# A GRU, attention, convolution and mixture-of-experts block on one core: two buffer sets for the rotated products, other orders in the first and last attention groups, and a reordered beginning

## The chip, the cores and the metric
The kernel runs as one program on one core of one Trainium2 chip. The metric is the device time of one execution in microseconds; lower is better. The kernel before takes 391.72 us, the median of three runs (391.29 to 392.5).

## The reference
Input `x` is 32 sequences of 32 steps of 256 channels, float32. Cut to what matters:
```python
# 1. GRU over the 32 steps, starting from cond (32 x 256); all states are kept
r = sigmoid(i_r + h_r); z = sigmoid(i_z + h_z)
n = tanh(i_n + r * h_n)
h = (1.0 - z) * n + z * h
# 2. attention over the states: 32 heads of 64, rotary positions, causal
q = rope(states @ Wq.T); k = rope(states @ Wk.T); v = states @ Wv.T
x = x + softmax(mask(q @ k.T / 8)) @ v @ Wo.T + bo
# rope: q * cos + rotate_half(q) * sin
# 3. causal depthwise convolution of x with cond as the filter, plus bias
y = conv(x, cond[:, None, :]) + b
# 4. 8 experts of width 128, the best 2 per token
x = x + sum(top2_weight * (silu(y @ w1) * (y @ w2)) @ w3)
```

## The kernel before
All five engines run hand-written programs of their own, and semaphores tie them together. What follows another is set by the order of the code on each engine and by the waits; there is no planner.

**Beginning.** SP's queue (SyncE) loads the bias, the GRU's input weights `wih`, the state weights `whh` (gates R, then N and Z together) and the inputs from step 4 on (`X_FIRST`). ScalarE's queue loads the start state `h0` and the first four steps of inputs. TensorE writes zero products (`keep_clock`, 20 in all, `WARM`), then sums the bias. ScalarE prepares `x_now`, the scaled inputs of a step, copies the bias from PSUM, seeds the gates, and halves the state weights of R and N into `whh_half` (L815). Then the recurrence starts: two steps per turn of a loop, 16 turns. In every step TensorE adds products of inputs (L470) and of the state (L477), ScalarE takes the tanh and VectorE updates and transposes the state. GpSimd splits the states into a high and a low fp16 part (`hs_hi`, `hs_lo`); all large products are three fp16 products of such parts (L459 to L461). In turns 3 to 13 ScalarE and GpSimd also split the first weights, which arrive in `arena` from `w_first` in two loads; the second is waited for ahead of turn 9 (`A_SPLIT_2`).

**Attention.** The 32 heads are worked in 8 groups of 4, and the 32 sequences in two halves. For a group g and each half and each of k and q (`pair` 0 and 1) there is one rotation: TensorE projects into PSUM (`project_qk`), VectorE (`rotate`) multiplies the projection with the sines (L1095) and the cosines (L1096) into `prods`, SP swaps the halves of the heads of the sine products with four DMAs (`swap`, L404, into `swapped`), and GpSimd adds the two (`add_products`, L1407) into `k_s` or `q_s`. ScalarE spreads k into `k_bd` (`spread_k`, L872), TensorE scores (`score`, L594). The softmax goes VectorE (`softmax_front`, L1106 to L1110), ScalarE (`exponent`, L895), VectorE (`softmax_back`, L1114 to L1124), ScalarE (`spread_p`, L912). TensorE multiplies with the values (`attend`, L609 and L618; the values come from `project_v` and ScalarE's `take_v`, L905), ScalarE and VectorE split the result into `o_hi` (`head_o`, L900) and `o_lo` (`tail_o`, L1133), and TensorE projects it back (`project_o`).

`prods` and `swapped` have one buffer for k and one for q; both halves use them in turn. Thus a rotation waits until GpSimd has added the one before it in its buffer:
```python
                if isinstance(j, int) and j == 0:
                    if n >= 2:
                        dve.wait_ge(qk_rotated, n - 1)
                else:
                    dve.wait_ge(qk_rotated, j * 4 + (n - 1))
```
Each group's work overlaps the next one's. The loop of groups 0 to 5 is the steady part; the code ahead of it and `last_groups` fill and empty it. The weights of later groups are loaded and split as the groups go on (`split_all` on GpSimd, L1412 and L1414).

**End.** The residual and the convolution follow. Its filter is laid into `conv_bd`, whose two halves GpSimd clears at the beginning (L1377), from `conv_w`, which lies in `xT` (`split_conv`, `spread_conv`). Then the experts run in four quarters.

## Time and profile before
| | us |
|---|---|
| median of 3 runs | 391.72 |
| the profiled execution | 392.04 |
| its span | 389.8 |
| first state product | 10.33 |
| first rotation starts | 86.44 |
| period of a steady attention group | 26.24 |
| first product of the last `project_o` | 305.66 |

The span is what the profiler saw from the first to the last instruction; 2.24 us of the execution's time lie around it. Busy times per engine over the span: TensorE 359.5, VectorE 306.2, ScalarE 228.6, GpSimd 199.2. A row of the profile names the engine, the line of the kernel, the operation, what it writes and reads, and the idle time before it with what ended it. PE is TensorE, PEld its weight loads, DVE VectorE, ACT ScalarE, POOL GpSimd, SPq SP's queue. PEclk is the granted clock of TensorE as a share of 2.4 GHz; 0.50 is its level of 1.2 GHz.

### The profile page before, as it was taken

The numbers are of one execution on the slowest core, as the hardware profiler recorded it, in microseconds if no ns is written. First come the engines' busy times: TensorE is split into PE (matmuls) and PEld (weight loads), VectorE is DVE, ScalarE is ACT, GpSimd is POOL, SyncE is SP. The second block draws the span as 40 slices with busy tenths as digits, with TensorE's granted clock in tenths as the row PEclk, the third lists the DMA queues.
The fourth block names the chain that finished last, engine by engine and source line by source line (L and its number), as shares of the span: only waits on it lengthen the run. The fifth ranks groups of instructions, "written<-read, shape, count | busy, mean of one in ns | idle before, by whom it ended". The sixth has DMA issues, their size and how long they took to land.

```text
span 389.8 us, 19022 instructions
## 1 busy us (share of the span) xinstructions
PE 359.5 (92%) x8005; PEld 256.7 (66%) x8005; DVE 306.2 (79%) x716; ACT 228.6 (59%) x507; POOL 199.2 (51%) x171
## 2 busy tenths in 40 slices
PE   7899998997978999999999999999959999999995
PEld 3788887862545465565664654756646589888884
DVE  2577777776588979979969889799674797988886
ACT  4568888763258656667475576575756645344442
POOL 9545777754443747947678488479566000000000
PEclk9999999999898999999999999999988999999999
DMA  7492000015543264254452652542672100000000
GB/s 274 156 389 80 0 0 0 0 54 119 112 97 77 58 192 110 81 141 101 144 125 56 193 121 83 138 108 71 143 165 40 17 3 3 2 27 28 0 27 27
DMA packets 20742, 34.72 MB, mean 89 GB/s; under 512 B 11376, under 2 KB 12912, under 8 KB 20464
## 3 DMA queue, kind: packets, MB, share of 16 engines
q1 hardware_dynamic: 20304, 34.26, 32.0%
q8 instruction: 15, 0.25, 0.3%
q10 hardware_dynamic: 416, 0.16, 0.2%
q14 instruction: 7, 0.06, 0.0%
HBM read 15.54 MB, written 1.05 MB: 43 GB/s over the span
## 4 chain that ended last, share of the span: by engine, by line
PE 58%; DVE 15%; DMA 8%; POOL 6%; SPq 4%; issue 4%; ACT 3%; DVEq 0%; ACTq 0%; POOLq 0%
PE ps_qk L459 7%; PE ps_qk L461 7%; PE ps_qk L460 7%; DMA w_gru<-arena 6%; POOL arena L1407 5%; PE ps_s L477 5%; SPq L404 4%; PE ps_o L459 4%; PE ps_o L461 4%; PE ps_o L460 4%; PE ps_o L477 4%; DVE arena L1095 3%; PE ps_s L459 3%; PE ps_s L460 3%; PE ps_s L461 3%
## 5 line engine op out<-in xcount | busy, mean ns | idle before, releaser
L1407 POOL TENSOR_TENSOR arena<-arena,w_gru 128x1024 f32<-128x1024 f32 x32 | 75.4, 2356 | 64.9 <-DMA w_gru<-arena 59.9
L1095 DVE TENSOR_TENSOR arena<-ps_qk,tab 128x1024 f32<-128x1024 f32 x32 | 38.8, 1214 | 28.4 <-PE ps_qk L461 17.2
L459 PE MATMUL ps_qk<-hs_hi,w_lo 128*128 128x512 f16 (+2 forms) x132 | 50.2, 383 | 3.1 <-DVE arena L1096 2.7
L912 ACT COPY p_bd<-turned 32x512 f32<-32x512 f32 x64 | 39.4, 615 | 20.4 <-DVE turned L1124 19.8
L461 PE MATMUL ps_qk<-hs_hi,w_hi 128*128 128x512 f16 (+2 forms) x132 | 50.2, 383 | 0.0
L460 PE MATMUL ps_qk<-hs_lo,w_hi 128*128 128x512 f16 (+2 forms) x132 | 50.0, 381 | 0.0
L872 ACT COPY k_bd<-arena 64x1024 f32<-64x1024 f32 x32 | 33.3, 1042 | 26.1 <-POOL arena L1407 25.9
L1096 DVE TENSOR_TENSOR arena<-ps_qk,tab 128x1024 f32<-128x1024 f32 x32 | 38.8, 1213 | 0.0
L459 PE MATMUL ps_o<-w_hi,hs_lo 128*128 128x256 f16 x128 | 35.7, 279 | 1.3 <-ACT v_s L905 1.1
L460 PE MATMUL ps_o<-w_lo,hs_hi 128*128 128x256 f16 x128 | 35.6, 279 | 0.0
L461 PE MATMUL ps_o<-w_hi,hs_hi 128*128 128x256 f16 x128 | 35.6, 278 | 0.0
L459 PE MATMUL ps_s<-o_hi,w_lo 128*128 (+1 forms) x128 | 34.9, 273 | 0.3 <-DVE arena L1296 0.3
L905 ACT COPY v_s<-ps_o 128x512 f32<-128x512 f32 x32 | 18.5, 587 | 28.3 <-PE ps_o L461 28.3
L461 PE MATMUL ps_s<-o_hi,w_hi 128*128 (+1 forms) x128 | 34.9, 273 | 0.0
L460 PE MATMUL ps_s<-o_lo,w_hi 128*128 (+1 forms) x128 | 34.9, 273 | 0.0
L594 PE MATMUL ps_s<-k_bd,arena 128*32 128x64 f32 x1024 | 18.6, 227 | 7.6 <-POOL arena L1407 7.0
L459 PEld LDWEIGHTS ps_qk<-hs_hi,w_lo 128*128 128x128 f16 x132 | 13.1, 99 | 18.5 <-DVE arena L1096 3.2
L459 PE MATMUL ps_qk<-o_hi,w_lo 128*128 128x512 f16 x64 | 24.3, 380 | 0.9 <-DVE o_lo L1133 0.9
L1005 ACT CAST k_bd<-arena 128x256 f16<-128x256 f32 x32 | 13.0, 405 | 20.2 <-DVE arena L1296 20.1
L594 PEld LDWEIGHTS ps_s<-k_bd,arena 128*32 128x32 f32 x1024 | 16.0, 114 | 12.9 <-issue 6.2
L460 PE MATMUL ps_qk<-o_lo,w_hi 128*128 128x512 f16 x64 | 24.3, 379 | 0.0
L461 PE MATMUL ps_qk<-o_hi,w_hi 128*128 128x512 f16 x64 | 24.3, 379 | 0.0
(177 smaller groups left out, 983.9 us busy)
## 6 DMA issues: line engine op xcount, KB each, us to landing
w_gru<-arena SPq DMA_DIRECT2D x128, 128.0 KB, 2.4
raw_qk<-w_qk_dram SPq DMA_DIRECT2D x6, 512.0 KB, 3.2
arena<-w_first_dram SPq DMA_DIRECT2D x1, 2520.0 KB, 10.1
arena<-w_first_dram SPq DMA_DIRECT2D x1, 2100.0 KB, 14.7
raw_v<-w_v_dram SPq DMA_DIRECT2D x7, 256.0 KB, 2.7
raw_o<-w_o_dram SPq DMA_DIRECT2D x7, 256.0 KB, 2.8
w_gru<-w_conv_dram SPq DMA_DIRECT2D x2, 512.0 KB, 3.2
conv_bd<-xT SPq DMA_DIRECT2D x8, 128.0 KB, 2.8
```

What stands on the lines that cost most here:

```text
L404: sp.dma_start(swapped[into:into + HALF, pair, :], prods[of:of + HALF, pair, 1, :])\
L459: pe.matmul(ps, a_lo, b_hi, start=first, stop=False)
L460: pe.matmul(ps, a_hi, b_lo, start=False, stop=False)
L461: return pe.matmul(ps, a_hi, b_hi, start=False, stop=last)
L477: mm = pe.matmul(bank[BATCH * c:BATCH * (c + 1), cols], rows[:, k, :], w[:, k, c, :], start=False, stop=last and k == KC - 1, skip_group_c ...
L594: mm = pe.matmul(ps_s[STEPS * b:STEPS * (b + 1), half, at:at + PAIR], q_s[:, hp, seq, :], k_bd[:, hp, seq, :, :], start=True, stop=True, s ...
L872: last = nc.scalar.copy(k_bd[rows, :, half * BH:(half + 1) * BH, e, :], k_s[rows, :, half * BH:(half + 1) * BH, :])
L905: nc.scalar.copy(v_s[:, 2 * n:2 * n + 2, :], ps_o[:, n % 2, :]).then_inc(v_ready, 1)
L912: last = nc.scalar.copy(p_bd[part, half, :, STEPS * (b % 2):STEPS * (b % 2 + 1)], turned[part, half, :, :])
L1095: nc.vector.tensor_tensor(into[:, 1], src, over(sin, 2 * BH), ALU.mult).then_inc(qk_sines, 1)
L1096: nc.vector.tensor_tensor(into[:, 0], src, over(cos, 2 * BH), ALU.mult).then_inc(qk_products, 1)
L1407: nc.gpsimd.tensor_tensor(into, cosines, sines, ALU.add).then_inc(qk_rotated, 1)
```

## The change
- `prods` and `swapped` have a set of buffers for each half. The second set lies in the second half of `conv_bd` and in `xT`. A rotation thus waits for the sum of four rotations before. The second half of `conv_bd` is cleared after the last group's sums, and `conv_w` is moved to the end of `arena` and made in two turns. SP waits ahead of the first swap into `xT` until x has been read from there.
- In the first groups `project_v(0)` has three of its four pairs ahead of `score(0, 1)`, and ScalarE takes three value tiles ahead of `spread_p(0, 0)`, the fourth in the middle of it.
- In the last groups all of `project_o(6)` comes first, then one pair of `project_v(7)`, then `score(7, 1)` and the other three pairs.
- At the beginning the state weights of R and N are first in SP's queue, then `wih`, then Z; ScalarE halves the state weights ahead of the bias and the inputs. The first input load holds six steps; the rest of x is loaded behind step 1's gates, ahead of the first weights, and waited for ahead of turn 2. The weights' second load is waited for ahead of turn 5. There are 5 zero products after the first 5, and 4 more behind the bias product. VectorE waits for Z's weights before it transposes the start state.
```diff
-A_SPLIT, A_SPLIT_2, A_SPLIT_END = 3, 9, A_LOOPS - 2
+A_SPLIT, A_SPLIT_2, A_SPLIT_END = 3, 5, A_LOOPS - 2
-X_FIRST = 4
+X_FIRST = 6
-WARM = 20
+WARM_FIRST, WARM_LAST = 5, 4
...
-        prods = arena[:, 2 * qk_cols:4 * qk_cols].rearrange("p (u n c) -> p u n c", u=2, n=2)
+        prods = [arena[:, 2 * qk_cols:4 * qk_cols].rearrange("p (u n c) -> p u n c", u=2, n=2),
+                 conv_bd[:, CH_GROUPS // 2:CH_GROUPS].rearrange("p g c t n -> p (g c t n)").bitcast(F32)
+                 .rearrange("p (u n c) -> p u n c", u=2, n=2)]
...
-        swapped = gru_weights[:, 0:4 * TH].rearrange("p (u c) -> p u c", u=2)
+        swapped = [a[:, 0:4 * TH].rearrange("p (u c) -> p u c", u=2)
+                   for a in (gru_weights, xT[:, :, :, :].rearrange("p k t b -> p (k t b)"))]
...
             sp.dma_start(bias_raw[:, :], gate_bias).then_inc(bias_loaded, 16)
+            for gate in (R, N):
+                sp.dma_start(whh[:, gate], w_hh[:, gate]).then_inc(whh_loaded[gate], 16)
             sp.dma_start(wih, w_ih).then_inc(wih_loaded, 16)
-            sp.dma_start(whh[:, R], w_hh[:, R]).then_inc(whh_loaded[0], 16)
-            sp.dma_start(whh[:, N:Z + 1], w_hh[:, N:Z + 1]).then_inc(whh_loaded[1], 16)
+            sp.dma_start(whh[:, Z], w_hh[:, Z]).then_inc(whh_loaded[Z], 16)
+            sp.wait_ge(update_gates, 2)
             sp.dma_start(xT[:, :, X_FIRST:STEPS, :], x_t[:, :, X_FIRST:STEPS, :]).then_inc(x_loaded, 16)
-            sp.wait_ge(update_gates, 2)
...
             for half in range(2):
+                if half == 1:
+                    sp.wait_ge(x2_updated, 4)
                 for pair in range(2):
                     swap(0, half, pair)
...
-            keep_clock(WARM - 5, ps_qk[:, 0, :])
+            keep_clock(WARM_FIRST, ps_qk[:, 0, :])
             pe.wait_ge(ones_ready, CB)
             pe.wait_ge(bias_ready, 1)
             pe.matmul(ps_qk[:, 1, 0:4 * CW], ones16[:, :], bias16[:, :], start=True, stop=True).then_inc(bias_summed, 1)
+            keep_clock(WARM_LAST, ps_qk[:, 0, :])
...
                 pe.wait_ge(x2_updated, g * 4 + 4)
-                project_o(g, HALF_FIRST[0:2])
+                project_o(g, HALF_FIRST)
+                pe.wait_ge(v_w_ready, g + 1)
+                project_v(g + 1, range(1))
                 score(g + 1, 1)
-                pe.wait_ge(v_w_ready, g + 1)
-                project_v(g + 1)
-                project_o(g, HALF_FIRST[2:4])
+                project_v(g + 1, range(1, 4))
...
-            project_v(0, range(2))
+            project_v(0, range(3))
             score(0, 1)
-            project_v(0, range(2, 4))
+            project_v(0, range(3, 4))
...
-            gru_steps(0, False)
+            with act.Fori(0, A_SPLIT - 1) as i:
+                gru_steps(i, False)
             act.wait_ge(x_loaded, 16)
-            with act.Fori(1, A_SPLIT) as i:
-                gru_steps(i, False)
+            gru_steps(A_SPLIT - 1, False)
...
-            take_v(0, range(2))
+            take_v(0, range(3))
             act.wait_ge(pool_set, 1)
-            spread_p(0, 0)
+            spread_p(0, 0, range(2))
+            take_v(0, range(3, 4))
+            spread_p(0, 0, range(2, TILE_B))
             exponent(0, 1)
-            take_v(0, range(2, 4))
...
+            dve.wait_ge(whh_loaded[Z], 16)
+            nc.vector.transpose(stateT[:, 1, :, :].rearrange("p e b -> p (e b)"), state[:, :]).then_inc(state_ready, 1)
...
-                if isinstance(j, int) and j == 0:
-                    if n >= 2:
-                        dve.wait_ge(qk_rotated, n - 1)
-                else:
-                    dve.wait_ge(qk_rotated, j * 4 + (n - 1))
+                if not (isinstance(j, int) and j == 0):
+                    dve.wait_ge(qk_rotated, j * 4 + (n - 3))
...
+            pool.wait_ge(qk_rotated, 4 * GROUPS)
             split_all(raw_v, V_AT, 4 * (GROUPS - 2) + SPLITS + 1, v_w_ready)
             split_all(raw_o, WO_LAST_AT, 4 * (GROUPS - 2) + SPLITS + 2, o_w_ready)
+            zero_conv(1)
             split_conv(1)
```

How the instructions stand, at three places. First ScalarE at the beginning of the program, before the change (`soft` holds the halved state weights, `x_now` the scaled inputs; ps_s and ps_qk are PSUM banks):
```order
L794 ACTIVATE state<-state 128x64 [waits h0_loaded]
L797 ACTIVATE x_now<-xT 128x64 [waits x_first_loaded]
L797 ACTIVATE x_now<-xT 128x64
L800 COPY bias_s<-ps_qk 128x256 [waits bias_summed,banks_written]
L807 COPY ps_s<-bias_s 128x64 [waits bias_taken]
L804 COPY ps_s<-bias_s 128x64
L815 ACTIVATE soft<-w_gru 128x512 [waits whh_loaded0,none_kept]
L815 ACTIVATE soft<-w_gru 128x512 [waits whh_loaded1]
```
and ScalarE at the same place now:
```order
L806 ACTIVATE state<-state 128x64 [waits h0_loaded]
L811 ACTIVATE soft<-w_gru 128x512 [waits whh_loaded0,none_kept]
L811 ACTIVATE soft<-w_gru 128x512 [waits whh_loaded1]
L815 COPY bias_s<-ps_qk 128x256 [waits bias_summed,banks_written]
L822 COPY ps_s<-bias_s 128x64 [waits bias_taken]
L819 COPY ps_s<-bias_s 128x64
L828 ACTIVATE x_now<-xT 128x64 [waits x_first_loaded]
L828 ACTIVATE x_now<-xT 128x64
```
The wait for the first inputs has gone from the front of this piece to its end. Next VectorE's first four rotations (two rows each, sines and cosines), before:
```order
L1095 TENSOR_TENSOR arena<-ps_qk,tab 128x1024 [waits qk_projected,w_split,consts_loaded]
L1096 TENSOR_TENSOR arena<-ps_qk,tab 128x1024
L1095 TENSOR_TENSOR arena<-ps_qk,tab 128x1024 [waits qk_projected]
L1096 TENSOR_TENSOR arena<-ps_qk,tab 128x1024
L1095 TENSOR_TENSOR arena<-ps_qk,tab 128x1024 [waits qk_rotated,qk_projected]
L1096 TENSOR_TENSOR arena<-ps_qk,tab 128x1024
```
and VectorE's same rotations now:
```order
L1107 TENSOR_TENSOR arena<-ps_qk,tab 128x1024 [waits qk_projected,w_split,consts_loaded]
L1108 TENSOR_TENSOR arena<-ps_qk,tab 128x1024
L1107 TENSOR_TENSOR arena<-ps_qk,tab 128x1024 [waits qk_projected]
L1108 TENSOR_TENSOR arena<-ps_qk,tab 128x1024
L1107 TENSOR_TENSOR conv_bd<-ps_qk,tab 128x1024 [waits qk_projected]
L1108 TENSOR_TENSOR conv_bd<-ps_qk,tab 128x1024
```
The third rotation writes into `conv_bd` and waits for its projection alone. Last TensorE in `last_groups`, before: the end of the first half of `project_o(6)`, `score(7, 1)` (L594) and the first products of `project_v(7)` (into ps_o):
```order
L460 MATMUL ps_qk<-o_lo,w_hi 128x512
L461 MATMUL ps_qk<-o_hi,w_hi 128x512
L594 MATMUL ps_s<-k_bd,arena 32x64 [waits qk_rotated,k_spread]
L594 MATMUL ps_s<-k_bd,arena 32x64 x31
L459 MATMUL ps_o<-w_hi,hs_lo 128x256 [waits o_split,v_w_ready]
```
and TensorE there now, from the end of all of `project_o(6)`:
```order
L471 MATMUL ps_qk<-o_lo,w_hi 128x512
L472 MATMUL ps_qk<-o_hi,w_hi 128x512
L470 MATMUL ps_o<-w_hi,hs_lo 128x256 [waits o_split,v_w_ready]
L471 MATMUL ps_o<-w_lo,hs_hi 128x256
L472 MATMUL ps_o<-w_hi,hs_hi 128x256
```
followed on TensorE, behind the twelve products of that first pair, by:
```order
L471 MATMUL ps_o<-w_lo,hs_hi 128x256
L472 MATMUL ps_o<-w_hi,hs_hi 128x256
L606 MATMUL ps_s<-k_bd,arena 32x64 [waits qk_rotated,k_spread]
L606 MATMUL ps_s<-k_bd,arena 32x64 x31
L470 MATMUL ps_o<-w_hi,hs_lo 128x256 [waits o_split]
```
The wait for GpSimd's split of the value weights (`v_w_ready`) now stands ahead of the score, and the second half of `project_o(6)` ahead of both.

## Rows read from the trace of the kernel before
**Rows 1.** Busy time by stage: us, each engine's busy time, granted clock, DMA share, GB/s.
```profile
86.40:126.00 39.60, 32.54 (x438) 18.01 (x440) 28.66 (x33) 19.39 (x27) 16.75 (x9) 0.91 0.43 96
...
152.35:178.60 26.25, 25.77 (x394) 15.66 (x386) 22.57 (x31) 16.90 (x27) 18.43 (x13) 1.00 0.46 120
...
283.60:303.00 19.40, 15.27 (x201) 10.31 (x193) 10.41 (x17) 11.54 (x19) 12.42 (x8) 0.82 0.54 110
```
**Rows 2.** Timeline of VectorE, third rotation: start, us, instruction, idle time before it.
```profile
94.61 1.23 DVE L1095 TENSOR_TENSOR arena<-ps_qk,tab 128x1024 f32<-128x1024 f32 x1 [3.32 <-POOL arena L1407]
```
**Rows 3.** Timeline of TensorE, the waits of the first attention stage.
```profile
97.02 0.39 PE L459 MATMUL ps_qk<-hs_hi,w_lo 128*128 128x512 f16 x1 [2.74 <-DVE arena L1096]
...
117.68 0.18 PE L609 MATMUL ps_o<-warm 128*64 128x32 f16 x1 [2.39 <-ACT v_s L905]
...
123.44 0.20 PE L609 MATMUL ps_o<-warm 128*64 128x32 f16 x1 [0.17 <-DVE o_lo L1133]
```
**Rows 4.** The chain that ended last, third rotation's swap: start, us, what.
```profile
97.70 3.90 DMA w_gru<-arena
```
**Rows 5.** The page's costliest groups: count, busy us, mean ns, idle before.
```profile
L1407 POOL TENSOR_TENSOR arena<-arena,w_gru 128x1024 f32<-128x1024 f32 x32 | 75.4, 2356 | 64.9 <-DMA w_gru<-arena 59.9
...
L872 ACT COPY k_bd<-arena 64x1024 f32<-64x1024 f32 x32 | 33.3, 1042 | 26.1 <-POOL arena L1407 25.9
```
**Rows 6.** Timelines of VectorE and ScalarE, softmax of group 0.
```profile
107.19 0.69 DVE L1108 TENSOR_REDUCE stats<-ps_s 128x16 f32<-128x512 f32 x1
...
115.83 0.60 ACT L895 ACTIVATE ps_s<-soft 128x512 f32<-128x512 f32 x1
...
118.95 2.50 ACT L912 COPY p_bd<-turned 32x512 f32<-32x512 f32 x4 [1.42 <-DVE turned L1124]
```
**Rows 7.** Busy time and granted clock behind two of TensorE's waits.
```profile
97.02:101.24 4.22, 4.22 (x13) 1.42 (x13) 2.36 (x2) 0.00 (x0) 0.00 (x0) 0.63 0.63 139
290.52:302.25 11.73, 11.52 (x125) 8.31 (x125) 5.86 (x10) 6.67 (x12) 7.79 (x6) 0.76 0.36 60
```
**Rows 8.** Timelines of ScalarE and TensorE ahead of the first step.
```profile
8.14 0.40 ACT L797 ACTIVATE x_now<-xT 128x64 f32<-128x64 f32 x2 [3.91 <-DMA xT<-x_t_dram]
...
9.13 1.15 ACT L815 ACTIVATE soft<-w_gru 128x512 f32<-128x512 f32 x2
...
9.27 0.43 PE L470 MATMUL ps_o<-w_gru,x_now 128*32 128x64 f32 x16 [1.15 <-DVE ps_o L1046]
...
10.33 0.43 PE L477 MATMUL ps_s<-soft,turned 128*32 128x64 f32 x16 [0.18 <-ACT soft L815]
```
**Rows 9.** Busy time and GB/s in two stretches with large loads.
```profile
2.00:8.00 6.00, 6.00 (x20) 2.28 (x18) 0.89 (x5) 2.19 (x4) 5.94 (x3) 1.00 0.94 320
...
14.70:29.80 15.10, 13.56 (x852) 12.53 (x856) 12.04 (x61) 9.42 (x42) 5.81 (x13) 1.00 0.91 357
```
**Rows 10.** The page's DMA issues: count, KB each, median us from issue to landing.
```profile
xT<-x_t_dram SPq DMA_DIRECT2D x1, 896.0 KB, 8.2
w_gru<-w_ih_dram SPq DMA_DIRECT2D x1, 768.0 KB, 4.5
...
xT<-x_t_dram ACTq DMA_DIRECT2D x1, 128.0 KB, 6.9
```
**Rows 11.** Timeline of ScalarE, first instructions of step 4 and step 10.
```profile
20.55 0.22 ACT L807 COPY ps_qk<-bias_s 128x64 f32<-128x64 f32 x1 [0.47 <-DVE turned L1073]
...
34.42 0.20 ACT L807 COPY ps_qk<-bias_s 128x64 f32<-128x64 f32 x1
```
**Rows 12.** Timelines of TensorE and GpSimd in the last groups.
```profile
290.52 1.94 PE L594 MATMUL ps_s<-k_bd,arena 128*32 128x64 f32 x64 [3.91 <-POOL arena L1407]
...
291.45 1.16 POOL L1414 TENSOR_TENSOR w_lo<-raw_v,w_hi 128x512 f16<-128x512 f32 x1
...
292.67 0.40 PE L459 MATMUL ps_o<-w_hi,hs_lo 128*128 128x256 f16 x1 [0.21 <-POOL w_lo L1414]
...
303.47 0.20 PE L609 MATMUL ps_s<-warm 128*64 128x32 f16 x1
```

More of the change, by code:

```diff
@@ L266, in block_kernel @@
         wih_loaded = sem("wih_loaded")
-        whh_loaded = [sem(f"whh_loaded{part}") for part in range(2)]
+        whh_loaded = [sem(f"whh_loaded{gate}") for gate in range(3)]
         none_kept = sem("none_kept")
@@ L314, in block_kernel @@
         qk_products = sem("qk_products")
-        qk_swapped = [sem(f"qk_swapped{pair}") for pair in range(2)]
+        qk_swapped = [[sem(f"qk_swapped{half}{pair}") for pair in range(2)] for half in range(2)]
         qk_rotated = sem("qk_rotated")
```

47 lines of the change are left out of this document (23 added, 24 removed).

## The prediction
> **What bounds the kernel now.** I read the busy time by stage first [rows 1]. The steady attention groups are full: in the 26.25 us from 152.35 TensorE is busy for 25.77 at a granted clock of 1.00. Nothing the change does can shorten these. The first attention stage (86.4 to 126) is not full: 32.54 busy us in 39.60, with a mean clock of 0.91. The last groups (283.6 to 303) neither: 15.27 in 19.40, at 0.82. The reader is to see that the possible gain lies in these two stages and in the beginning, before the first recurrent step.
>
> In the first attention stage I looked for what ends VectorE's and TensorE's waits. The third rotation, `rotate(0, 1, 0)`, waits 3.32 us for GpSimd's sum of the first one, since both use one buffer [rows 2]. TensorE waits behind them: 2.74 us at 97.02 for the rotation's products, then 2.39 us at 117.68 for `take_v`, and at 123.44 `attend(0, 1)` waits for `o_lo` [rows 3]. The chain from rotation to sum goes over four DMAs per rotation; the last of them needed 3.90 us from its issue at 97.70 to its landing [rows 4].
>
> **The first attention stage, worked out.** All times are on the clock of the profile of before. The two products of a rotation take about 1.2 each [rows 2], GpSimd's sum 2.36, a copy of half of `k_bd` 1.04 (two per `spread_k`) [rows 5]. The `exponent` and what is behind it in the softmax take 3.12 from 115.83 to the start of `spread_p` at 118.95, and its four copies 2.50 [rows 6]. The softmax's front is three operations of 0.69, 2.1 in all [rows 6].
> - With its own buffer the third rotation starts when TensorE has its projection, 91.6, not 94.61. The fourth follows at 94.2. So TensorE finds the products that it waited for at 97.02 ready at 94.1. Its 2.74 us wait goes, and with it the slow stretch that came behind.
> - TensorE: `project_qk(1, 0)` first pair to 96.7; `score(0, 0)` needs GpSimd's second sum (94.67 plus 2.36), 97.2 to 98.3; second pair to 100.9; two pairs of `project_v` to 103.5. The third pair needs a `take_v`, which stands behind `spread_k(0, 1)`. That one needs the third sum. Its swap is issued from 92.8 on; with the slow landing of 3.90 the sum runs 98.75 to 101.1, `spread_k` to 103.3, the exponent to 103.9, `take_v` to 104.5. So the third pair ends at 105.85, `score(0, 1)` at 106.95, the fourth at 108.3, `project_qk(1, 1)` first pair at 110.9. (Before, this last piece ran from 112.53 to 115.3.)
> - `attend(0, 0)` starts at 110.9 and not 117.68, since the probabilities are spread at 110.2: ScalarE has taken three value tiles in a row and one between the copies of `spread_p`. Second pair to 114.7.
> - `attend(0, 1)` needs `o_lo` of the first half. ScalarE: exponent(0, 1) at 110.2, plus 3.12 and 2.50 gives 115.8; `head_o` twice, `tail_o` twice, and TensorE goes on at about 117.75, before 123.44: **5.7 earlier**. But it has idled 3.0 us ahead of that. Both idles of this stage in the profile, 2.74 and 2.39, were followed by a stretch at half the clock, in which the 512-column products start 0.43 apart instead of 0.22 (mean clock 0.63 from 97.02 to 101.24, 0.76 from 290.52 to 302.25 [rows 7]). I count that once more; about 0.5 of it is not covered by other waits up to the second score of group 1.
> The term is **-5.2**. Its bounds: below, -3.5, if the swaps become the next wait (GpSimd's sums then keep their spacing of before and only the first, 3.32, is gone). Above, -6.8, if no DMA issue stalls here and the clock stays up. From group 1 on the period is 26.24 on either side, so the lead is kept and nothing is added.
>
> **The beginning.** Before: `x_now` waits for the first inputs until 8.14, ScalarE then copies the bias, seeds the gates and halves the state weights until 10.28, and TensorE starts the state products at 10.33 [rows 8]. The halving (1.15) is on the path, and so is the input's arrival. Now the two state weights are first in SP's queue, the halving is done while the inputs are still coming, and behind the inputs ScalarE has only the two scalings (0.40). So TensorE's input products start about 0.3 after the first inputs or right after `w_ih`, whichever is last, and the state products 0.83 later, as from 9.27 before.
> The load's size up to that point: 129+512+768+256+32+192 KB is 1.93 MB, and the queues moved 320 GB/s from 2 to 8 us [rows 9], so all of it is in at 8.1, even if the small load of ScalarE's queue is served last. State products at 9.3 at the latest: -1.0. If the small load comes earlier, `w_ih` decides: 1.67 MB are in at 7.3, state products at 8.4, -1.9. In the profile the small load of 128 KB took 6.9 us, though 768 KB of the other queue took 4.5 [rows 10]: it was served nearly last. I take **-1.4**. The range of this term is +0.5 (below) to -2.2.
> The trace shows the first inputs landing late. The Trainium skill ("DMA: Bandwidth & Descriptors", Queues, rings and completion order) says that each DMA engine goes round its queues a packet at a time, but that a semaphore write waits for that engine's earlier writes on all queues. By it the inputs would land with the halved weights ahead of `w_ih`, and the term would be -1.9; the 6.9 us of the trace speaks for the second half of that rule, so I stay with the rows.
> The last state weights (gate Z) are waited for by VectorE's first transpose into `stateT`; behind it stands the first step's work, which needs products that start after 8.4. Landing at 8.1 costs nothing. If they came later than about 9.2 every 1 us would cost 1 us.
> The warm products: 15 are now 5, and 4 behind the bias product. TensorE is kept busy to about 7.0 and then idles 1.4 to 1.5. Before it idled 1.15 at the same place [rows 8] and kept its clock. Cost 0.
>
> **The moved loads.** `x` (0.85 MB) is now issued behind step 1's gates, at 14.74, and is waited for at ScalarE's seed of step 4, 20.55 [rows 11]. The 768 KB load of the beginning took 4.5 us [rows 10], so it should be there at 19.2 to 19.5: 1 us of cover. If it took the 8.2 us of its own row, the recurrence would stand 2.4 us. `w_first` is cut at 5 instead of 9 loops, so its second part (3.78 MB) is waited for ahead of step 10, at about 34.4 [rows 11]. x, `w_first` and what shared the engines before are 6.24 MB; at 357 GB/s [rows 9] that is 17.5 us, in at 32.2. Cost 0, cover 2.2 us. Behind x in SP's queue stand both parts, the tables and the raw weights; the tables are used only behind the recurrence.
>
> **The last groups.** Before: TensorE has done half of `project_o(6)` at 286.6, waits 3.91 for the last sum and scores at 290.52, slowly (1.94, which is about 1.1 at full clock); `project_v(7)` finds its weights ready at 292.67, 0.21 after the score [rows 12]. Attend(7, 1) starts at 303.47, when the probabilities are spread. Now all of `project_o(6)` (another 2.6) fills the wait up to 289.1. But the first pair of `project_v(7)` stands ahead of `score(7, 1)`, and it needs GpSimd's split of the value weights, the two operations behind the last sum, done at 292.61. So the score moves from 290.52 to 294.1 at full clock, to 295.4 at the low one. Behind the score: 1.1 or 1.5, front 2.1, then 3.12 and 2.50 as above; ScalarE no longer holds the exponent behind the second `take_v` (that cost it 3.1 before). `attend(7, 1)` starts at 303.1 at full clock, at 304.8 at the low one, against 303.47. The wait is 3.6 us, and the profile's of 3.91 was followed by the low clock, so I take nearer to the bad end: **+1.0**, bounds -0.5 and +1.8.
> GpSimd's clearing of the second half of `conv_bd` (3.5 us at 9.7 before) goes from the beginning to 294.9, ahead of `split_conv(1)`. The conv weights are then ready at 302.1 instead of 298.55, spread by 308; `convolve(1)` starts at 316.4. Nothing, with 8 us of cover. In the beginning GpSimd is free at 9.7 instead of 13.2, which it must be since the first state comes 1.4 earlier.
>
> **Sum.** -5.2 -1.4 +1.0 = -5.6. The profiled execution took 392.04 (span 389.8 and 2.24 around it); 386.4. Its median of three is 0.3 lower. I predict **386.2**.
>
> **The rivals.**
> - *The swaps take the place of the buffer's wait.* SP issues four DMAs of 0.59 to 0.63 per rotation, one after another, and the engines' mean share while they run is near 1. Then four rotations done early only queue up: the first stage gives 3.5, the beginning 1, the last groups +1.5: 388.7. For it: the 3.90 landing [rows 4]. Against: what TensorE waits for first is products, which no swap delays. 0.13.
> - *No low clock and no stalled issue:* -6.8 -1.9 -0.5 gives 382.8. For it: the idles may fall otherwise. Against: every idle over 2.3 us of these stages had its slow stretch. 0.08.
> - *Slower: TensorE loses its clock in the recurrence.* The idle after fewer warm products lets the clock fall to its 1.2 GHz level as the steps begin. A step issues about 1.76 us of products in 2.27; at half clock it would be some 3.5, +1.25 a step. Five slow steps (11 us) eat the whole gain, all 31 would give 425. Against: a clock of 0.76 over 11.73 us [rows 7] is 5.6 us at the lower level, after an idle of 3.91, and this idle is 1.5; such a stretch costs up to 3 us and leaves 389. 0.03.
> - *A load is late.* x as slow as in its own row: 2.4 us lost, 388.6; `w_first` later than 40 us would make it slower altogether. 0.05.
> - *The change doesn't do what it says:* the third rotation is still held by something, and only the beginning is won: 390.7. The order of VectorE's instructions shows no wait for sums there. 0.02.
> My forecast (383.7 to 388.3) has 0.69.
>
> The range 383.3 to 389.2 leaves out less than 2 in 10. A difference of 0.3% (1.2 us) is about what a measurement of this kernel can tell from none. Faster by more than that 0.93, within it 0.03, slower 0.04.
>
> **What would show it.** Right: in the profile after, `rotate(0, 1, 0)` starts as soon as its projection is done, the 2.74 us wait of TensorE is gone, `attend(0, 1)` comes 5 to 6 us earlier relative to the first rotation, group periods stay at 26.2; the first state product starts at 8.4 to 9.3; and TensorE waits 3 to 4 us in front of `project_v(7)` for GpSimd's `w_lo`. Wrong: a wait of ScalarE for x or `w_first` in the recurrence, a clock under 1 in it, a wait of the scores for GpSimd that has grown, or last groups that are shorter by more than half a us.

## The result and the profile after

The changed kernel takes 386.76 us, the median of four executions (386.61 to 388.52), against 392.11 (391.29 to 394.18): ratio 0.987, 95% interval 0.982 to 0.992. Predicted were 386.2 and 383.3 to 389.2. Its profiled execution took 386.63, with a span of 384.7 where the one of before had 389.8: 5.1 less. The sum is near; two of its three terms are not, and one that the prediction put at nothing is not nothing.

Four marks cut both spans in the same places: the first rotation, `attend(0, 1)`, `attend(7, 1)` and the end.

| | first state product | first rotation | from there to attend(0, 1) | on to attend(7, 1) | on to the end |
|---|---|---|---|---|---|
| before | 10.33 | 86.44 | 37.00 | 180.03 | 86.3 |
| after | 11.03 | 87.28 | 30.39 | 180.62 | 86.4 |
| difference | +0.70 | +0.84 | -6.61 | +0.59 | +0.1 |

The +0.59 has three parts, each read from `attend(g, 1)` of one group to that of the next: +0.48 from group 0 to 1 (27.37 against 26.89), where the slow stretch behind the first stage lies, -0.69 over the five steady periods up to group 6 (130.56 against 131.25), and +0.80 from group 6 to 7 (22.69 against 21.89).

**The beginning** lost time. Timelines of TensorE and VectorE of the changed kernel (start, us, instruction, idle time before it and what ended it), which answer to [rows 8]:
```profile
5.66 1.17 PE L526 MATMUL ps_qk<-warm 128*128 128x512 f16 x4
9.78 0.65 PE L481 MATMUL ps_o<-w_gru,x_now 128*32 128x64 f32 x16 [2.96 <-DMA w_gru<-w_ih_dram]
...
11.03 0.68 PE L488 MATMUL ps_s<-soft,turned 128*32 128x64 f32 x16
...
10.11 0.24 DVE L1066 STREAM_TRANSPOSE stateT<-state 128x64 f32<-128x64 f32 x1 [1.25 <-DMA w_gru<-w_hh_dram]
```
ScalarE there, the second halving and the scaling of the inputs (the copies that seed the gates lie between them):
```profile
7.44 0.63 ACT L811 ACTIVATE soft<-w_gru 128x512 f32<-128x512 f32 x1 [2.70 <-DMA w_gru<-w_hh_dram]
...
8.76 0.40 ACT L828 ACTIVATE x_now<-xT 128x64 f32<-128x64 f32 x2
```
and the DMA issues (count, KB, median us to landing), which answer to [rows 10]:
```profile
w_gru<-w_ih_dram SPq DMA_DIRECT2D x1, 768.0 KB, 7.3
...
xT<-x_t_dram ACTq DMA_DIRECT2D x1, 192.0 KB, 7.5
```
The halving was done by 8.0 as planned and the inputs were scaled by 9.1, but `w_ih`, third in its queue now, landed 7.3 us after its issue instead of 4.5, and TensorE idled 2.96 for it. The windows (us of each engine, the granted clock, the DMA share, GB/s) show how the loads ended, and what followed on TensorE:
```profile
2.00:8.00 6.00, 4.82 (x14) 1.72 (x12) 0.76 (x4) 3.26 (x7) 5.94 (x3) 1.00 0.90 296
8.00:10.00 2.00, 0.22 (x9) 0.25 (x13) 0.49 (x2) 1.21 (x7) 1.75 (x1) 0.84 0.18 70
9.78:13.00 3.22, 3.22 (x131) 3.22 (x134) 0.24 (x1) 0.34 (x2) 0.00 (x0) 0.54 0.02 5
```
Up to 8 us the rate is 296 GB/s, not far from the 320 of [rows 9]. Then it drops to 70 with 0.18 of the engines' time busy. Cut finer, the tail looks like this:
```profile
8.80:9.60 0.80, 0.00 (x0) 0.00 (x0) 0.05 (x1) 0.47 (x3) 0.80 (x1) 0.84 0.13 51
```
A share of 0.13 is the time of two of the sixteen engines; which engines these were no row shows. Issued at 2.12, `w_ih` landed at 9.4 by its 7.3, inside this tail, and TensorE's first product followed at 9.78. The other three profiles with this beginning have it at 9.69 to 9.73 (e4, e5, e9). (The Trainium skill, "DMA: Bandwidth & Descriptors", on why a DMA increments its semaphore by 16 and not by 1, has it that the engines of a DMA finish independently and each adds its own increment; the rows agree in so far as the load landed in the tail and not where the bytes divided by the rate would put it, 8.1.)

**The first attention stage** gained 6.61. VectorE's third rotation and TensorE's remaining waits, which answer to [rows 2, 3]:
```profile
92.57 1.23 DVE L1107 TENSOR_TENSOR conv_bd<-ps_qk,tab 128x1024 f32<-128x1024 f32 x1 [0.44 <-PE ps_qk L472]
...
97.98 1.10 PE L606 MATMUL ps_s<-k_bd,arena 128*32 128x64 f32 x64 [0.23 <-POOL arena L1420]
...
117.67 0.20 PE L621 MATMUL ps_o<-warm 128*64 128x32 f16 x1 [3.01 <-DVE o_lo L1145]
```
The rotation waits for its projection and for nothing else, TensorE's waits of 2.74 and 2.39 are gone, and one of 3.01 for `o_lo` is new. The stage answering to [rows 1], counted from the first rotation, has 3.4 busy us more in the same 39.60:
```profile
87.24:126.84 39.60, 35.96 (x478) 20.66 (x476) 33.85 (x40) 23.79 (x32) 21.50 (x11) 0.96 0.48 108
117.70:122.50 4.80, 4.44 (x133) 3.47 (x134) 4.37 (x6) 3.14 (x5) 4.34 (x3) 0.64 0.53 121
152.35:178.60 26.25, 25.90 (x380) 15.65 (x378) 22.70 (x31) 17.37 (x27) 18.33 (x13) 1.00 0.47 120
```
The second row is the slow stretch behind the 3.01; the third shows the steady groups as full as before. They are a little shorter all the same, since `score(g + 1, 0)` waits less for GpSimd's sum. The same score of one group, first before, then changed:
```profile
184.76 1.10 PE L594 MATMUL ps_s<-k_bd,arena 128*32 128x64 f32 x64 [0.51 <-POOL arena L1407]
```
```profile
179.17 1.10 PE L606 MATMUL ps_s<-k_bd,arena 128*32 128x64 f32 x64 [0.34 <-POOL arena L1420]
```

**The last groups**, TensorE, answering to [rows 12]:
```profile
286.59 0.40 PE L470 MATMUL ps_o<-w_hi,hs_lo 128*128 128x256 f16 x1 [3.38 <-POOL w_lo L1427]
...
295.73 0.18 PE L621 MATMUL ps_o<-warm 128*64 128x32 f16 x1 [1.32 <-ACT v_s L917]
298.29 0.20 PE L621 MATMUL ps_s<-warm 128*64 128x32 f16 x1 [1.29 <-ACT p_bd L924]
```
From `rotate(7, 1, 1)` to `attend(7, 1)` it takes 22.58 (275.71 to 298.29) instead of 21.78: the 0.8 foreseen as 1.0. The granted clock was 0.60 from 286.59 to 289.90: the pair of `project_v(7)` ran slowly, and the score behind it, at 289.27, took 1.10, its time at full clock. In this execution the clock stayed at 1.00 behind the two later waits. That is not always so, as the experiments show.

### The profile page after: what moved, and what is told of

Its sections match the earlier page's. It is cut to its first block, busy times and chain, and to the rows that moved or that the text cites. A ratio compares the mean times of both kernels' runs of the same rounds, so it can differ in the third digit from the quotient of the medians.

```text
span 384.7 us, 19010 instructions
## 1 busy us (share of the span) xinstructions
PE 356.3 (93%) x7999; PEld 256.3 (67%) x7999; DVE 306.6 (80%) x716; ACT 228.9 (60%) x507; POOL 199.5 (52%) x171
## 4 chain that ended last, share of the span: by engine, by line
PE 62%; DVE 14%; DMA 6%; POOL 5%; SPq 4%; ACT 4%; issue 4%; DVEq 0%; POOLq 0%; ACTq 0%
PE ps_qk L470 8%; PE ps_qk L472 7%; PE ps_qk L471 7%; PE ps_s L488 5%; POOL arena L1420 4%; PE ps_o L470 4%; PE ps_o L472 4%; PE ps_o L471 4%; PE ps_o L488 4%; SPq L411 4%; DMA xT<-conv_bd 4%; PE ps_s L606 3%; PE ps_s L470 3%; PE ps_s L472 3%; PE ps_s L471 3%
## 5 line engine op out<-in xcount | busy, mean ns | idle before, releaser
L1420 POOL TENSOR_TENSOR arena<-arena,w_gru 128x1024 f32<-128x1024 f32 x16 | 37.7, 2358 | 42.4 <-DMA w_gru<-arena 37.3
L470 PE MATMUL ps_qk<-hs_hi,w_lo 128*128 128x512 f16 (+2 forms) x132 | 49.0, 374 | 0.4 <-DVE hs_lo L1188 0.3
L471 PE MATMUL ps_qk<-hs_lo,w_hi 128*128 128x512 f16 (+2 forms) x132 | 48.9, 373 | 0.0
L472 PE MATMUL ps_qk<-hs_hi,w_hi 128*128 128x512 f16 (+2 forms) x132 | 48.9, 373 | 0.0
L1420 POOL TENSOR_TENSOR arena<-conv_bd,xT 128x1024 f32<-128x1024 f32 x16 | 37.9, 2367 | 16.7 <-DMA xT<-conv_bd 16.7
L1107 DVE TENSOR_TENSOR conv_bd<-ps_qk,tab 128x1024 f32<-128x1024 f32 x16 | 19.5, 1222 | 18.2 <-PE ps_qk L472 15.5
L1397 POOL CAST hs_hi<-stateT 128x64 f32 (+1 forms) x31 | 14.7, 475 | 22.3 <-DVE stateT L1093 22.3
L472 PEld LDWEIGHTS ps_qk<-hs_hi,w_hi 128*128 128x128 f16 x132 | 12.9, 98 | 15.1
```

What stands on the lines that cost most here:

```text
L470: pe.matmul(ps, a_lo, b_hi, start=first, stop=False)
L471: pe.matmul(ps, a_hi, b_lo, start=False, stop=False)
L472: return pe.matmul(ps, a_hi, b_hi, start=False, stop=last)
L1107: nc.vector.tensor_tensor(into[:, 1], src, over(sin, 2 * BH), ALU.mult).then_inc(qk_sines, 1)
L1397: nc.gpsimd.tensor_copy(hi, stateT[:, u, :, :]).then_inc(hs_hi_saved, 1)
L1420: nc.gpsimd.tensor_tensor(into, cosines, sines, ALU.add).then_inc(qk_rotated, 1)
```

## The experiments

All are built from the changed kernel. The table has the median of each kernel's executions, its ratio to the kernel before with the 95% interval, and the marks of its profiled execution. "Old" is as in the kernel before.

| kernel | us | ratio | first state product | first rotation | to attend(0, 1) | to attend(7, 1) | to the end |
|---|---|---|---|---|---|---|---|
| e1 old beginning | 387.40 | 0.987 (0.985 to 0.990) | 9.86 | 85.98 | 31.43 | 181.68 | 88.1 |
| e2 16 warm products | 387.81 | 0.987 (0.984 to 0.990) | 10.65 | 87.34 | 31.24 | 182.50 | 86.9 |
| e3 w_ih first | 387.56 | 0.989 (0.985 to 0.992) | 11.35 | 88.05 | 30.41 | 181.76 | 87.7 |
| e4 old last groups | 386.63 | 0.984 (0.981 to 0.988) | 10.38 | 86.97 | 30.43 | 180.60 | 86.6 |
| e5 changed, again | 388.35 | 0.989 (0.985 to 0.994) | 10.40 | 87.09 | 30.41 | 182.19 | 86.4 |
| e6 buffers only | 384.81 | 0.980 (0.977 to 0.983) | 10.08 | 86.39 | 29.75 | 180.15 | 86.6 |
| e7 buffers, first order | 386.29 | 0.986 (0.983 to 0.989) | 10.36 | 86.39 | 30.37 | 180.11 | 86.6 |
| e8 e7, o, score, v | 385.14 | 0.981 (0.978 to 0.984) | 10.56 | 87.12 | 30.40 | 180.05 | 89.0 |
| e9 e6, new beginning | 385.01 | 0.982 (0.979 to 0.985) | 10.36 | 86.88 | 29.74 | 180.47 | 86.6 |
| e10 e6, seeds first | 384.52 | 0.981 (0.978 to 0.984) | 9.87 | 86.10 | 29.74 | 180.44 | 86.6 |
| e11 e6, three pieces | 385.07 | 0.983 (0.981 to 0.986) | 10.04 | 86.11 | 29.74 | 178.41 | 86.4 |
| e12 joined | 384.04 | 0.981 (0.978 to 0.983) | 9.61 | 85.82 | 29.88 | 179.86 | 87.3 |

One kernel's times scatter by 1 to 6 us here: the changed kernel's from 383.68 to 389.38, e6's only from 383.31 to 384.88. The changed kernel alone has medians of 386.76 and 388.35, so medians tell no difference of 1 us for it, and hardly one of 0.8 for the steadier kernels. The stage from the first rotation to `attend(0, 1)` repeats within 0.15 for like kernels and tells more; only e1 and e2 stand out, with a wait of TensorE that the others have not (0.85 for `take_v` and 1.09 for GpSimd's sum). The first rotation itself is less steady: with the old beginning it stands at 85.98 to 87.12.

**e1_begin_old** undoes all of the new beginning.
```diff
-X_FIRST = 6 ; WARM_FIRST, WARM_LAST = 5, 4 ; A_SPLIT_2 = 5
+X_FIRST = 4 ; WARM_FIRST, WARM_LAST = 15, 0 ; A_SPLIT_2 = 9
 SP:      loads w_ih, w_hh R, w_hh N and Z, x ahead of the first step
 ScalarE: scaling of the inputs, bias, seeds, halving
```


> The changed kernel with the beginning of the kernel before (order of loads, 4 inputs first and x early, ScalarE's order, 15 warm products, the gate-Z transpose, the cut of w_first at 9). Theory: the new beginning loses about 0.8 us (first rotation at 87.28 instead of 86.44) and nothing behind it gives that back. Then this kernel takes 385.8, its first rotation stands at 86.4, and the stage behind it is as in the changed kernel (attend(0, 1) 30.4 after it). Rival: the start of the recurrence only moves a wait, and the whole stays at 386.6.

The first rotation came at 85.98, 1.3 earlier, and the median was 387.4, against an expected 385.8: none of it shows there. The profile is of the slowest of its six executions (389.15) and says where that one lost it: `attend(0, 1)` came after 31.43, not 30.4, `attend(7, 1)` stood 24.0 behind `rotate(7, 1, 1)`, not 22.6, and the last part took 88.1. Its windows behind the wait ahead of `attend(7, 1)`:
```profile
299.10:305.90 6.80, 6.80 (x78) 3.71 (x79) 4.33 (x6) 3.44 (x6) 0.00 (x0) 0.55 0.33 48
```
with this wait ahead of it on TensorE:
```profile
299.09 0.24 PE L619 MATMUL ps_s<-warm 128*64 128x32 f16 x1 [1.29 <-ACT p_bd L922]
```
The same 1.29 as in the changed kernel, which kept its clock there; here TensorE fell to 0.55, over `attend(7, 1)` and `project_o(7)`. So the profile of the changed kernel was lucky in this, and my expectation of 385.8 held the late stages for fixed.

**e2_warm16** adds warm products.
```diff
-WARM_FIRST, WARM_LAST = 5, 4
+WARM_FIRST, WARM_LAST = 5, 16
```


> The changed kernel with 16 instead of 4 warm products behind the bias product, which keep TensorE busy up to about 9.6. Theory: of the lost time the larger part is the clock, at 0.50 from 10 to 12.6 after an idle of 2.96. With TensorE busy the clock stays at 1.00, the input products start at about 9.8 all the same (the load of w_ih), the state products at 10.45 instead of 11.03 and end at 11.6 instead of 13.0: 385.2 to 385.5. Rival: only the late load counts and the clock costs nothing that lasts: 386.6.

The clock stayed at 1.00, as expected, and the first rotation did not move (87.34 against 87.28). Two rows of TensorE say why:
```profile
12.90 0.43 PE L488 MATMUL ps_s<-soft,turned 128*32 128x64 f32 x16 [0.27 <-DVE turned L1083]
14.48 0.37 PE L488 MATMUL ps_o<-soft,turned 128*32 128x64 f32 x12 [1.11 <-issue]
```
TensorE stalls 1.11 in step 1 on nothing that the profile shows as a wait. The kernel before has such a stall of 0.55 at the same product, e10 one of 0.72; the changed kernel, slow over step 0, has none. What the slow clock takes there, the stall does not take again. The changed kernel's own second profile (e5) says the same without any edit. It kept its clock over step 0, had its first state product at 10.40 instead of 11.03, and then stalled:
```profile
9.50:13.00 3.50, 3.00 (x200) 2.87 (x203) 1.47 (x8) 1.02 (x5) 0.24 (x1) 1.00 0.02 6
```
```profile
14.47 0.25 PE L488 MATMUL ps_o<-soft,turned 128*32 128x64 f32 x2 [1.16 <-issue]
```
Its first rotation came at 87.09, against 87.28. (The 16 products of e2 were also too many: they ended at 9.96, and the last state weights had landed at 9.35.) That the clock was the larger part of the loss is refuted.

**e3_wih_first** turns the order of the loads.
```diff
-    for gate in (R, N):
-        sp.dma_start(whh[:, gate], ...)
     sp.dma_start(wih, w_ih).then_inc(wih_loaded, 16)
-    sp.dma_start(whh[:, Z], ...)
+    for gate in (R, N, Z):
+        sp.dma_start(whh[:, gate], ...)
```


> The changed kernel with w_ih issued ahead of the state weights of gates R and N, all else as changed. Theory: w_ih was late because 512 KB stand ahead of it in its queue; it now lands at 6.5 to 7. The state weights then land at about 9, the halving stands ahead of the scaling of the inputs on ScalarE, and the input products start at about 10: 386.2 to 386.8, no gain from this edit alone. Rival: the loads of the first microseconds are slow whatever their order (215 to 300 GB/s), w_ih lands after 8 here too, and the kernel takes 387.5 or more.

`w_ih` landed after 4.5 us, so its place in the queue had made it late. Then the state weights were late (6.4, the halving at 8.00), with the scaling of the inputs behind it, and TensorE began at 10.07 after 3.73 of idle:
```profile
10.07 0.65 PE L480 MATMUL ps_o<-w_gru,x_now 128*32 128x64 f32 x16 [3.73 <-ACT x_now L827]
```
The beginning needs all three loads before its second product group; the order chooses which one is waited for, and here ScalarE's halving, bias copies and scaling (8.00 to 10.07) stand behind the late one. The total, 387.56, is at the rival's figure, but not by the rival's mechanism: `w_ih` did not land after 8.

**e4_last_old** undoes the order of the last groups.
```diff
-project_o(g, HALF_FIRST); project_v(g + 1, range(1)); score(g + 1, 1); project_v(g + 1, range(1, 4))
+project_o(g, HALF_FIRST[0:2]); score(g + 1, 1); project_v(g + 1); project_o(g, HALF_FIRST[2:4])
```


> The changed kernel with TensorE's order of the last groups as before (half of project_o(6), score(7, 1), project_v(7), the other half of project_o(6)). Theory: the new order costs 0.8 to 1.0, so this one takes 385.6 to 385.8, its score(7, 1) waits for GpSimd's last sum and stands about 9 us after rotate(7, 1, 1), and attend(7, 1) 21.8 after it instead of 22.6. Rival: the 0.8 is no cost of the order but of where the low clock falls; the time stays within 0.2 of 386.6.

`attend(7, 1)` stood 21.68 behind `rotate(7, 1, 1)`, as theory had it (21.8), but the median, 386.63, was where the rival put it. Only the marks of all kernels decide. From `attend(0, 1)` to `attend(7, 1)` the five profiles with the new order (changed, e1, e2, e3, e5) have 180.62 to 182.50, mean 181.75; the six with the old one (before, e4, e6, e7, e9, e10) 180.03 to 180.60, mean 180.30. The rest of the span has a mean of 87.1 with the new and 86.6 with the old. From `rotate(7, 1, 1)` to `attend(7, 1)` alone the new order has 22.58 to 24.35, mean 23.40, and the old one 21.68 to 23.01, mean 22.11.

**e5_changed_again** is the changed kernel beside the next three.

> The changed kernel itself once more, in the same rounds as the three below. Theory: its time is not one number. The idles of TensorE behind score(7, 1) (1.3 and 1.3) bring a second slow stretch of about 3 us over attend(7, 1) and project_o(7) in some executions and not in others, so its times lie from 386.6 to 388.5, and the median above 386.8. Rival: it repeats 386.6 within 0.3 in every execution, and the scatter of the last runs was that of their chip.

Its executions took 383.68 to 389.38, even wider than expected, with a median above 386.8 as expected. The best one had a mean clock of 0.996, the worst 0.975. The new order of the last groups has four idles of TensorE (3.4, 1.3, 1.3, 0.7 in the first profile), and the profiles differ in which of them the clock falls behind.

**e6_buffers_only** has the four buffers and everything else old; **e7_buffers_first** has the new order of the first group besides. The difference of the two:
```diff
 TensorE:
-            project_v(0, range(2)); score(0, 1); project_v(0, range(2, 4))
+            project_v(0, range(3)); score(0, 1); project_v(0, range(3, 4))
 ScalarE:
-            take_v(0, range(2)); spread_p(0, 0); exponent(0, 1); take_v(0, range(2, 4))
+            take_v(0, range(3)); spread_p(0, 0, range(2)); take_v(0, range(3, 4))
+            spread_p(0, 0, range(2, TILE_B)); exponent(0, 1)
```


> The kernel before with the four buffers alone (and what they need: the swaps of the second half wait for x2, half of conv_bd is cleared late, conv_w moves); beginning and all orders as before. Theory: rotate(0, 1, 0) no longer waits 3.3 for the sum and TensorE's idle of 2.74 is gone with its slow stretch; but attend(0, 0) still waits for take_v of the third value pair, which stands behind the exponent. Worth 3.5 to 4.5 of the first stage and 0.6 in the steady groups: 387.2 to 388.2. Rival: the orders add nothing and the buffers give all of it: 386.0 (then the next kernel is the same).

> The four buffers and the new order of the first group; beginning and last groups as before. Theory: this has the whole gain of the first stage (attend(0, 1) 30.4 after the first rotation instead of 37.0) and neither of the two losses: 385.2 to 385.9, about 1 faster than the changed kernel in the same rounds. Rival: the losses are scatter, and it takes what the changed kernel takes, within 0.3.

Both expectations failed, in the same way: e6 is the faster. Its `attend(0, 1)` stands 29.75 behind the first rotation: the buffers alone are worth 7.25 in this stage, where 3.5 to 4.5 was expected. It takes 384.81, 7.1 less than the kernel before in the same rounds, with an interval (0.9774 to 0.9827) that lies below e7's (0.9831 to 0.9888). Both have the first rotation at 86.39, so the timelines of ScalarE can be laid side by side. e7:
```profile
104.84 0.59 ACT L915 COPY v_s<-ps_o 128x512 f32<-128x512 f32 x1 [0.72 <-PE ps_o L471]
106.01 1.25 ACT L922 COPY p_bd<-turned 32x512 f32<-32x512 f32 x2 [0.58 <-DVE turned L1132]
107.29 0.58 ACT L915 COPY v_s<-ps_o 128x512 f32<-128x512 f32 x1
107.90 1.24 ACT L922 COPY p_bd<-turned 32x512 f32<-32x512 f32 x2
109.16 0.60 ACT L905 ACTIVATE ps_s<-soft 128x512 f32<-128x512 f32 x1
112.28 2.50 ACT L922 COPY p_bd<-turned 32x512 f32<-32x512 f32 x4 [2.51 <-DVE turned L1132]
```
e6:
```profile
106.01 2.50 ACT L922 COPY p_bd<-turned 32x512 f32<-32x512 f32 x4 [1.89 <-DVE turned L1131]
108.54 0.60 ACT L905 ACTIVATE ps_s<-soft 128x512 f32<-128x512 f32 x1
109.16 1.07 ACT L915 COPY v_s<-ps_o 128x512 f32<-128x512 f32 x2
111.65 2.50 ACT L922 COPY p_bd<-turned 32x512 f32<-32x512 f32 x4 [1.42 <-DVE turned L1131]
```
`spread_p(0, 0)` begins at 106.01 in both. In e7 the fourth `take_v` (0.58) lies between its copies, and the exponent of (0, 1) and everything behind it come 0.62 later: `attend(0, 1)` at 116.76 instead of 116.14. The value tiles that it fetches early are needed only by `attend(0, 0)`, which has slack. Of the 1.5 between the medians the profiles show this 0.6 (spans 383.5 and 382.9); the rest is unexplained.

**e8_o_score_v** is e7 with another order of the last groups.
```diff
-project_o(g, HALF_FIRST[0:2]); score(g + 1, 1); project_v(g + 1); project_o(g, HALF_FIRST[2:4])
+project_o(g, HALF_FIRST); score(g + 1, 1); project_v(g + 1)
```


> As the kernel above, but in the last groups TensorE does all of project_o(6), then score(7, 1), then all of project_v(7). Theory: the other half of project_o(6) (2.6) fills most of the wait of 3.7 ahead of the score, the idle of 1.1 is too short for the clock to fall, the score takes 1.1 instead of 1.9 and attend(7, 1) stands 21.0 behind rotate(7, 1, 1) instead of 21.8: 0.5 to 0.9 faster than the kernel above, 384.6. Rival: the pieces moved ahead are missing behind project_v(7), TensorE idles there 2.5 before attend(7, 0), and a slow stretch falls on the attends instead: no faster than the kernel above, or 1 slower.

Something of both came about. The score took 1.10 behind an idle of 1.12, and the median fell by 1.15, though `attend(7, 1)` stood 21.56 behind `rotate(7, 1, 1)` and not 21.0. But TensorE then idled 1.16, 1.14 and 1.29, and the profiled execution, its worst (388.4), lost its clock over the attends:
```profile
297.57:303.50 5.93, 5.93 (x75) 3.30 (x76) 3.54 (x6) 3.40 (x5) 0.00 (x0) 0.50 0.61 91
```
**e9_begin_new** is e6 with the new beginning, the diff of e1 the other way round.

> The kernel with the buffers alone, but with the new beginning (order of loads, halving first, 5 and 4 warm products, x and w_first later). Theory: in five profiles with the old beginning the first rotation stood at 85.98 to 87.12 (median 86.39), in the three with the new one and few warm products at 86.97 to 87.28. So the new beginning costs 0.7, first rotation at 87.1, and the time is 385.5 (ratio to before 0.982 instead of 0.980). Rival: the total does not follow, because the following waits take up 0.7: 384.8.

The first rotation came at 86.88, 0.5 later, and the span was 0.8 longer; the ratios (0.982, 0.980) have overlapping intervals. Over all profiles with few warm products the first rotation stands at a mean of 87.06 with the new beginning (changed, e4, e5, e9) and 86.41 with the old one (before, e1, e6, e7, e8, e11). The new beginning costs 0.65 at the first rotation, with ranges that touch (86.88 to 87.28 and 85.98 to 87.12; the late one of the old, e8, stalled 1.10 in step 1). What of it reaches the end is below what the medians can tell: 385.01 lies between theory and rival.

**e10_seeds_first** takes from the new beginning only ScalarE's bias and seeds ahead of the inputs.
```diff
-            (wait for the inputs, scaling)  bias_s copy  seed_update(0)  seed_reset()
+            bias_s copy  seed_update(0)  seed_reset()  (wait for the inputs, scaling)
```


> The kernel with the buffers alone and the old beginning, but ScalarE copies the bias and seeds the gates while it waits for the inputs, as the new beginning does, and the bias product stands behind the fifth warm product. The loads are those of before. Theory: what was right in the new beginning is this part; the inputs land at 7.7 to 8.1 as before, and 0.7 of copies leave the path between them and the halving: first state product at 9.4 to 9.7 instead of 10.1 to 10.3, first rotation at 85.7, 384.1. Rival: TensorE's later issue stall grows by the same amount and the first rotation stays at 86.4: 384.8.

The 0.7 of copies did leave the path, but the first state product came only 0.2 earlier than in e6 (9.87, not 9.4 to 9.7) and the first rotation 0.3 earlier: the second halving waited for the load that holds gates N and Z,
```profile
9.19 0.63 ACT L826 ACTIVATE soft<-w_gru 128x512 f32<-128x512 f32 x1 [0.23 <-DMA w_gru<-w_hh_dram]
```
The rival, a stall that grows by what was won, did not show: the stall was 0.72, and 0.82 in e6. (TensorE's bias product stands behind the fifth warm product here, as in the new beginning.)

**e11_three_quarters** is e6 with three pieces of `project_o(6)` ahead of the score.
```diff
-project_o(g, HALF_FIRST[0:2]); score(g + 1, 1); project_v(g + 1); project_o(g, HALF_FIRST[2:4])
+project_o(g, HALF_FIRST[0:3]); score(g + 1, 1); project_v(g + 1); project_o(g, HALF_FIRST[3:4])
```


> The kernel with the buffers alone, and in the last groups three of the four pieces of project_o(6) ahead of score(7, 1), one behind project_v(7). Theory: the wait ahead of the score falls from 4.0 to 2.7, the slow stretch behind it is shorter or not there, the score takes 1.1 to 1.9, and one piece is left for the wait ahead of attend(7, 0): 0.3 to 0.9 faster than with the buffers alone, 384.2, attend(7, 1) 21.2 behind rotate(7, 1, 1). Rival: the slow stretch falls whenever TensorE idles there and the order only moves it onto project_v and the attends: 384.8 or more.

`attend(7, 1)` stood 20.63 behind `rotate(7, 1, 1)`, 1.07 less than in e6, and the profiled execution took 382.49. It is the fastest of six: the other five took 384.3 to 385.5, and the median, 385.07, is the rival's figure. No gain is shown.

**e12_joined** puts e10 and e11 together and loads gate N apart from Z.

> What the runs so far point to, in one kernel: the four buffers, the old order of the first group, three pieces of project_o(6) ahead of score(7, 1), bias and seeds ahead of the inputs, and the weights of gate N in a load of their own ahead of gate Z. Theory: the halving no longer waits until 9.19 for the load that holds N and Z, the first state product comes at 9.5 and the first rotation at 85.8; with attend(7, 1) 20.7 behind rotate(7, 1, 1) the ratio to before is 0.979 (383.6). Rival: below 384.5 the time no longer follows such edits, since TensorE's stall for its instructions at 13 and the place of the slow stretches decide: 0.981.

The first state product came at 9.61 and the first rotation at 85.82, as expected. The last groups did not repeat e11: `attend(7, 1)` stood 21.47 behind `rotate(7, 1, 1)`, not 20.7, and the last part took 87.3. The time was 384.04, with a ratio of 0.981, the rival's figure. It has the lowest median of all and scatters least with e6 (383.65 to 384.74), but no interval sets it apart from e6 or e10. It is the version to keep beside e6: 7.5 below the kernel before in the same rounds, and 2.7 below the changed one's 386.76.

## Why the prediction was right, and where it was not

- **The buffers.** The mechanism was right: the rotation starts with its projection, TensorE's 2.74 goes, and the stage ends with a new idle of 3.0 for `o_lo`, foreseen in size and place. The size was off: -6.6 (30.39 against 37.00) where I had taken -5.2, near the upper bound of 6.8, and with the buffers alone -7.25, beyond it. Of the 1.4 between -6.6 and -5.2, 0.9 is the chain: I had let the third sum wait for a slow landing of 3.90, but GpSimd's third sum starts at 98.19 with 0.35 of waiting, 10.9 behind the first rotation where I had 12.3. The other 0.5 is the slow stretch that I had counted in; it came, and lies behind the mark (+0.48 from group 0 to group 1).
- **The order of the first group.** This step failed. I wrote that `attend(0, 0)` starts at 110.9 "since the probabilities are spread at 110.2: ScalarE has taken three value tiles in a row and one between the copies", and counted it with the gain. e6 against e7 shows that the order costs 0.6: the wait of 2.39 for `take_v` [rows 3] was itself a consequence of the late rotation, and it goes with the buffers alone (with the old order TensorE waits 0.48 there in e9 and not at all in e6). What ends the stage is `exponent(0, 1)` on ScalarE, and the order puts a copy ahead of it.
- **The beginning.** This step failed in sign: -1.4 foreseen, with bounds of +0.5 and -2.2, and +0.84 in the profile, +0.65 over the profiles. The first state product came at 11.03, not at 8.4 to 9.3. The failing piece is the landing of the loads. I divided bytes by a rate (1.93 MB at 320 GB/s, all in at 8.1), but the loads had a tail: 70 GB/s from 8 to 10 us. `w_ih` was waited for until 9.78, so the halving that was taken off the path had nothing to give. With `w_ih` first in the queue and the inputs scaled ahead of the halving (e12) the first rotation stands at 85.82; the other parts of the new beginning, the late x above all, were not tried alone. The second miss was the warm products, "idles 1.4 to 1.5 ... Cost 0": the idle was 2.96 and the clock fell. A clock under 1 in the recurrence was among my signs of being wrong. But e2 and e5 show that this cost nothing that lasts, since TensorE's issue stall in step 1 takes the same time at full clock. By the rule of the Trainium skill that the prediction weighed ("DMA: Bandwidth & Descriptors", Queues, rings and completion order) the inputs would land with the halved weights, ahead of `w_ih`. They did land ahead of it (8.7 against 9.4), but 1.3 behind the weights (7.4), and the term that went with the rule, -1.9, did not come.
- **The moved loads** cost nothing, as foreseen. x landed 5.1 us after its issue at 15.57, ahead of its use at 21.44, where ScalarE's wait is the usual one for VectorE (0.53). Nowhere in the recurrence does ScalarE wait for a load.
- **The steady groups** were put at nothing ("26.24 on either side"), and that was a miss. Their period is 26.11 (104.45 for four). In every profile with the four buffers it is 26.07 to 26.18, and before it is 26.23 to 26.26. The wait of the score for the sum is shorter by as much, 0.34 to 0.39 in the changed kernel against 0.48 to 0.54. It gives 0.7 over five periods.
- **The last groups.** +1.0 foreseen, +0.8 in the profile, with TensorE waiting 3.38 for `w_lo` ahead of `project_v(7)` as foreseen; at the low clock ran the pair of `project_v(7)`, and the score no longer. Over five profiles it is about +1.4, and another 0.5 behind `attend(7, 1)`, because two waits of 1.3 are new and the clock fell behind them in some profiles (0.55 in e1). I had counted one slow stretch. The late clearing and splitting for the convolution cost nothing: the part behind `attend(7, 1)` took 86.4 against 86.3.
- **The sum.** -5.6 against -5.1 of span, with misses of +2.2 in the beginning, -0.9 in the first stage with its slow stretch and -0.7 in the steady groups that nearly cancel. That the total came so near is in this part luck. The rivals: the first stage kept one slow stretch of its two and the last groups kept theirs, the swaps did not become the next wait, and the clock in the recurrence fell only over step 0. The scatter of the total, which the prediction did not speak of, is the part of the range that counted: the same kernel had a median of 388.35 beside e6 to e8.

## What to carry to other kernels

A change that bundles several edits is priced edit by edit, and a wait that only follows from another one is not a gain of its own: look at who ends it once the first is gone. Where a stage starts when the last of several loads has landed, reordering them here only changed which one was last, and the landing came in the tail of the loads, 1.3 us behind bytes over rate. Short idles of TensorE beside a long one were no gain here: behind two of 1.29 the clock fell to 0.55 and 0.50 (e1, e8). And a single profile can mislead: e11's was its fastest execution by 1.8 us, and e12, with the same last groups, did not repeat it.
